# An attention and routed feed-forward layer on one core: two small transfers issued from ScalarE, and a new order of small steps on GpSimd

### What is the reference?

```python
h = layernorm(x) * (1 + ca) + sa
q, k, v = split_heads(h @ w_qkv.T + b_qkv)               # 16 heads of 8
write = exterior(h_prev @ w1_write.T, h @ w2_write.T)      # 6 numbers a head, divided by their norm
read = exterior(h @ w1_read.T, h @ w2_read.T)
logits = q @ k.T * 8 ** -0.5 + (read @ (write @ J6).T) * decay ** distance * past * bias_scale
x = x + ga * (softmax(causal(logits)) @ v @ w_out.T + b_out)
h = layernorm(x) * (1 + cb) + sb
w = softmax(top_2(h @ Wg))
x = x + gb * sum_e(w[e] * ((silu(h @ W1[e]) * (h @ W2[e])) @ W3[e]))
```

### Which lines change?

The transfers of the peaks into the queries are issued by ScalarE right behind the copy that makes them, not by SyncE. On GpSimd the split of the peaks and the last remainder of the dimensions (now in step 1 of the next iteration) come before the inverse deviation of the second norm, which itself moves from step 0 to step 1; the four scatters stand in steps 4, 5, 6 and 6 where they stood in 4, 5, 6 and 7; the first remainder of the dimensions moves from step 5 to step 6, behind the inverse deviation of the first norm. ScalarE casts the second part of the dimensions in step 7, not 6, and applies the second norm in step 2, not 1. SyncE stores the dimensions directly ahead of the lines. In iterations below 0 ("filling") the line products, the line values and the remainders run on VectorE in place of GpSimd; for that the helpers take the engine as an argument, with the same operations.

```diff
+
+        def crosses(eng, ops, jb):
+
+            wait(eng, used["lines"], jb)
+            wait(eng, crossed, jb - 1)
+            settle(eng, crosses_settled)
+            for n in range(2):
+                p1 = lines[:, n].rearrange("p t (i h) -> p t i h", h=H)
...
+
+        def line_values(eng, ops, jb):
+
+            wait(eng, root_squared, jb)
+            a0, a1 = newton
...
+            wait(eng, ready["lineT"], jb - 1)
+            ops.tensor_tensor(line_tok[:].rearrange("p (k t) r h -> p k t r h", k=2),
+                              cross_all.rearrange("p k t (r h) -> p k t r h", h=H),
+                              a0[:].rearrange("p (k t) h -> p k t h", k=2).unsqueeze(3).broadcast_to([P, 2, NT, 6, H]), ALU.mult)\
+              .then_inc(line_turn.sem, 1)
+
+        def decayed(eng, ops, jb):
+
+            wait(eng, used["lineT"], jb)
+            ops.tensor_tensor(
+                line_val[:, 2 * T:3 * T].rearrange("p (n k) -> p n k", n=2),
+                line_val[:, 0:2 * T].rearrange("p (n k) -> p n k", n=4)[:, 0:4:3, :],
+                v["line_decay"][:], ALU.mult).then_inc(line_decayed.sem, 1)
+
+        def line_remainder(eng, ops, jb):
+
+            wait(eng, line_high, jb)
+            ops.tensor_tensor(line_rest[:], line_val[:], line_part[:, 0, :], ALU.subtract).then_inc(line_rested.sem, 1)
+
+        def line_last(eng, ops, jb):
+
+            wait(eng, line_mid, jb)
+            ops.tensor_tensor(line_part[:, 2, :], line_rest[:], line_part[:, 1, :], ALU.subtract).then_inc(line_low.sem, 1)
+
+        def dim_remainder(eng, ops, jb):
+
+            wait(eng, dim_high, jb)
+            ops.tensor_tensor(dim_rest[:], dim_val[:], dim_part[:, 0], ALU.subtract).then_inc(dim_rested.sem, 1)
+
+        def dim_last(eng, ops, jb):
+
+            wait(eng, dim_mid, jb)
+            ops.tensor_tensor(dim_part[:, 2], dim_rest[:], dim_part[:, 1], ALU.subtract).then_inc(dim_low.sem, 1)
+
+        def filling(b):
+
+            return isinstance(b, int) and b < 0
+
...
@@ -567,6 +637,12 @@
                         half = slice(kq * P, kq * P + P)
                         spread(slots(par, kq, "raw"), line_part[:, :, kq * T:(kq + 1) * T], kq, lines_stored.sem)
                         spread(slots(par, kq, "decayed")[:, :, half], line_part[:, :, 2 * T + kq * P:2 * T + (kq + 1) * P], kq, lines_stored.sem)
+
+                def store_dims(jb, par):
+
+                    hold(dim_low, jb)
+                    for kq in range(2):
+                        spread(slots(par, kq, "dims"), dim_part[:, :, kq], kq, dims_stored.sem)
 
                 def load_rows(jb, par, half):
 
@@ -581,24 +657,13 @@
                     sp.dma_start(QF[par][0:RAW0, heads, :], kq_rows[par][1, 0:RAW0, heads, :]).then_inc(done, 16)
                     sp.dma_start(QI[par][RAW0:TOP, heads, :], kq_rows[par][1, RAW0:TOP, heads, :]).then_inc(done, 16)
 
-                def load_peaks(jb, par, half):
-
-                    hold(used[f"max{half}"], jb)
-                    sp.dma_start(QF[par][TOP:TOP + 3, 8 * half:8 * half + 8, :], peakT[half][:]).then_inc(peak_loaded[half].sem, 16)
-
                 def body(b, par):
                     if live(b + 1):
                         load_rows(b + 1, 1 - par, 1)
-                    if live(b):
-                        load_peaks(b, par, 1)
                     if live(b + 2):
+                        store_dims(b + 2, par)
                         store_lines(b + 2, par)
-                    if live(b + 1):
-                        load_peaks(b + 1, 1 - par, 0)
-                    if live(b + 2):
                         load_rows(b + 2, par, 0)
-                    if live(b + 3):
-                        store_dims(b + 3, 1 - par)
 
...
@@ -798,6 +863,8 @@
                             weigh(b, p + 1)
                         if p == 7 and live(b) and live(b + 1):
                             weigh(b + 1, 0)
+                        if filling(b):
+                            fill(b, p)
                         pb, pp = prescore(b, p)
                         if live(pb):
                             half, i = pp // 4, 2 * (pp % 4)
@@ -821,6 +888,20 @@
                         nc.vector.tensor_tensor(slot_at[:], B[:, 0:NT * E].rearrange("p (t e) -> p t e", t=NT),
                                                 v["ebase"][:].unsqueeze(1).broadcast_to([P, NT, E]), ALU.add)\
                           .then_inc(used["rank"].sem, 1)
+                def fill(b, p):
+
+                    if p == 0 and live(b + 2):
+                        decayed(dve, nc.vector, b + 2)
+                        dim_last(dve, nc.vector, b + 2)
+                    if p == 1 and live(b + 2):
+                        line_remainder(dve, nc.vector, b + 2)
+                        line_last(dve, nc.vector, b + 2)
+                    if p == 3 and live(b + 3):
+                        crosses(dve, nc.vector, b + 3)
+                    if p == 5 and live(b + 3):
+                        line_values(dve, nc.vector, b + 3)
+                        dim_remainder(dve, nc.vector, b + 3)
...
@@ -1009,6 +1090,10 @@
                         half = int(name[-1])
                         wait(act, peak_loaded[half], jb - 1)
                         nc.scalar.activation(peakT[half][:], B[0:24, 0:T], ACT.Copy, scale=-1.0).then_inc(done, 1)
+                        wait(act, used[name], jb)
+                        settle(act, act_settled)
+                        act.dma_start(QF[par][TOP:TOP + 3, 8 * half:8 * half + 8, :], peakT[half][:])\
+                           .then_inc(peak_loaded[half].sem, 16)
                     elif name == "res":
                         nc.scalar.activation(x_all[:, span(jb * T, T)], B[:, 0:T], ACT.Copy).then_inc(done, 1)
                     elif name == "attnT":
@@ -1057,6 +1142,8 @@
                             evacuate("v", b + 1, 1 - par)
                         if p == 4 and live(b):
                             heads_out(b, 0)
+                        if p == 1 and filling(b) and live(b + 2):
+                            line_second(b + 2)
                         small = [(name, off) for slot, _, name, off, bk in JOBS if slot == p and live(b + off)]
                         for name, off in small:
                             if name[:-1] != "head" and name not in ("route", "rank", "v", "norm2"):
@@ -1065,11 +1152,10 @@
                             wait(act, line_decayed, b + 2)
                             wait(act, lines_stored, b + 1)
                             nc.scalar.activation(line_part[:, 0, :], line_val[:], ACT.Copy).then_inc(line_high.sem, 1)
-                        if p == 1 and live(b - 2):
+                        if p == 2 and live(b + 2) and not filling(b):
+                            line_second(b + 2)
+                        if p == 2 and live(b - 2):
                             normalise(b - 2, shift2, rs2, nb2, xhat2, ready["norm2"], normed2)
-                        if p == 2 and live(b + 2):
-                            wait(act, line_rested, b + 2)
-                            nc.scalar.activation(line_part[:, 1, :], line_rest[:], ACT.Copy).then_inc(line_mid.sem, 1)
                         if p == 2 and live(b - 3):
                             wait(act, route_step, b - 3, 1)
                             wait(act, probs, b - 4)
@@ -1090,11 +1176,16 @@
                             nc.scalar.activation(root[:], norm_ln[:], ACT.Exp, scale=-0.5).then_inc(rooted.sem, 1)
                             wait(act, rooted, b + 3)
                             nc.scalar.activation(newton[0][:], root[:], ACT.Square).then_inc(root_squared.sem, 1)
-                        if p == 6 and live(b + 3):
+                        if p == 7 and live(b + 3):
                             wait(act, dim_rested, b + 3)
                             nc.scalar.activation(dim_part[:, 1], dim_rest[:], ACT.Copy).then_inc(dim_mid.sem, 1)
                         if p == 7 and live(b + 4):
                             normalise(b + 4, shift, rs1, nb1, xhat, ready["norm"], normed)
+
+                def line_second(jb):
+
+                    wait(act, line_rested, jb)
+                    nc.scalar.activation(line_part[:, 1, :], line_rest[:], ACT.Copy).then_inc(line_mid.sem, 1)
 
                 def normalise(jb, shift, rs, nb, xhat, read, done):
 
...
@@ -1121,38 +1212,40 @@
             def _(pool):
                 def body(b, par):
                     for p in range(8):
-                        if p == 0 and live(b + 2):
-                            decayed(b + 2)
-                        if p == 0 and live(b - 2):
-                            inverse_std(b - 2, var2, mv2, ve2, nm2, norm_step2, rs2, rstd2, nb2, shift2, normed2)
+                        if p == 0 and live(b + 2) and not filling(b):
+                            decayed(pool, nc.gpsimd, b + 2)
                         if p == 1 and live(b):
                             split_peaks(b, 1)
```

(91 more changed lines are left out.)

### What does the profiler show before the change?

One profiled execution on the slowest core, in us unless ns is written; L12 is line 12 of the kernel. 1 busy time (PEld: TensorE's weight loads), 2 busy tenths in 40 slices (PEclk: granted clock), 3 DMA queues, 4 the chain that ended last, 5 costly groups with the idle time before them and its releaser, 6 DMA issues. The chain is left out here.

```text
span 1244.7 us, 33824 instructions
## 1 busy us (share of the span) xinstructions
PE 991.3 (80%) x9409; PEld 778.6 (63%) x9410; DVE 911.8 (73%) x2382; ACT 726.1 (58%) x1612; POOL 849.5 (68%) x1493
## 2 busy tenths in 40 slices
PE   2348888888888888888888888888784299999967
PEld 2236666666666666666666666666663288878853
DVE  6027888988888888888888888898884455555547
ACT  2336676667666666766666677666544155555530
POOL 6566767888787787878778788877524166656550
PEclk9999999999999999999999999999996599999998
DMA  9156655555555555555555555454610433323229
GB/s 272 42 146 168 159 137 142 135 156 156 148 135 140 143 142 143 157 146 138 136 147 137 145 161 158 135 146 130 179 50 24 128 83 86 85 80 83 79 91 365
DMA packets 205989, 169.09 MB, mean 136 GB/s; under 512 B 56944, under 2 KB 183408, under 8 KB 205808
## 3 DMA queue, kind: packets, MB, share of 16 engines
q1 hardware_dynamic: 194400, 143.21, 42.7%
q0 software_dynamic: 8704, 18.04, 4.8%
q10 hardware_dynamic: 2832, 7.20, 1.6%
HBM read 90.81 MB, written 76.78 MB: 135 GB/s over the span
## 5 line engine op out<-in xcount | busy, mean ns | idle before, releaser
L807 DVE TENSOR_REDUCE peak<-pre 128x6 f32<-128x768 f32 x256 | 243.3, 950 | 80.0 <-PE pre L647 79.6
L1039 ACT ACTIVATE PT<-sc 128x768 f32<-128x768 f32 x256 | 206.8, 808 | 156.6 <-DVE sc L795 155.1
L632 PE MATMUL sc<-queries,KT 128*128 128x256 bf16 x512 | 142.5, 278 | 95.9 <-DMA queries<-peakT 47.7
L795 DVE TENSOR_TENSOR sc<-sc,tt 128x512 f32<-128x512 f32 x256 | 177.4, 693 | 40.1 <-PE sc L634 34.2
L1528 POOL DMA_INDIRECT yab<-y_out,xt x136 | 130.6, 960 | 106.6 <-issue 59.4
L828 DVE TENSOR_TENSOR tt<-inc,decay 128x512 f32<-128x512 f32 x256 | 174.0, 680 | 0.3 <-PE inc L621 0.3
L1210 POOL DMA_INDIRECT xg<-stage,slot_i x128 | 134.1, 1048 | 58.1 <-issue 38.8
L647 PE MATMUL pre<-causal,identb 128*128 128x256 bf16 x512 | 142.6, 279 | 0.0
L634 PE MATMUL sc<-identb,causal 128*128 128x256 bf16 x512 | 141.4, 276 | 0.0
L646 PE MATMUL pre<-KT,queries 120*128 120x256 bf16 x512 | 141.4, 276 | 0.0
L632 PEld LDWEIGHTS sc<-queries,KT 128*128 128x128 bf16 x512 | 50.0, 98 | 144.7 <-ACT PT L1039 72.3
(11 more groups left out here) (263 smaller groups left out, 2813.3 us busy)
## 6 DMA issues: line engine op xcount, KB each, us to landing
KT<-kq_rows SPq DMA_DIRECT2D x64, 480.0 KB
queries<-kq_rows SPq DMA_DIRECT2D x64, 336.0 KB
kq_rows<-dim_part SPq DMA_DIRECT2D x64, 192.0 KB, 2.2
kq_rows<-line_part SPq DMA_DIRECT2D x64, 144.0 KB
QI<-kq_rows SPq DMA_DIRECT2D x64, 144.0 KB
xt<-xg SPq DMA_DIRECT2D x136, 65.0 KB, 1.9
kq_rows<-dim_part SPq DMA_DIRECT2D x64, 128.0 KB, 2.2
kq_rows<-line_part SPq DMA_DIRECT2D x64, 96.0 KB
```

The source lines that it names most:

```text
L632: nc.tensor.matmul(sc[:, n, 0:T], KT[par][:, h, 0:P], QF[par][:, h, :], start=True, stop=False)
L795: nc.vector.tensor_tensor(diag, diag, tt[p % 2][:], ALU.add).then_inc(added.sem, 1)
L807: nc.vector.reduce_max(peak[half][:, i:i + 2, 0:3], pre[:, :, 0:3 * P].rearrange("p n (g k) -> p n g k", g=3), AX.X)\
L1039: nc.scalar.activation(PT[p % 4][:], sc[:, :, 0:3 * P], ACT.Exp).then_inc(exped.sem, 1)
```

### How long did it take before?

| what | before |
|---|---|
| time, median of 3 runs | 1251.67 us (1245.84 to 1256.09) |
| the profiled execution: time, span | 1246.53 us, 1244.7 us |
| busy share TensorE, VectorE, ScalarE, GpSimd | 80%, 73%, 58%, 68% |
| first and last start of an exponential of the attention loop | 96.8 us, 938.8 us |
| mean time of one such exponential (256 of them) | 808 ns |
| mean granted TensorE clock | 0.963 |

### What was predicted before the run?

Bound: a ring of TensorE, VectorE and ScalarE around one score buffer, VectorE the nearest limit. A net 1.2 us a batch times 32, about 38 us, plus 6 us in the filling gave 44 us: 1208 us, range 1172 to 1248 us.

### Faster or slower?

New time over old: 1.0435, so slower.

The change made the kernel slower: 1307.38 us, median of 10 runs (1296.46 to 1327.27), against 1250.59 us (1245.84 to 1256.09, 10 runs). The ratio is 1.0435, with a 95% interval of 1.0394 to 1.0476. Its first exponential of the attention loop starts at 94.9 us and its last at 1008.43 us; before it was 96.8 and 938.77 us. The stretch from the last exponential to the end of the span is 306.4 us after and 305.9 us before. So the time was lost in the attention loop.

The account below looks back on a forecast made before the run.

Parts of the forecast that it names:

- the peaks no longer share a queue with the row loads: Attention loop, TensorE held up by the peak transfer: moving the peaks' issue off SyncE was to gain 0.7 us a batch.
- GpSimd's waits: Attention loop, ScalarE held up by GpSimd: gains of 1.2 (lines), 0.8 (dimensions) and 0.2 us (normalisation) a batch.
- the wait of the decayed lines: Attention loop, ScalarE waiting for GpSimd's lines, 1.5 us a batch: should nearly vanish, counted as 1.2 us a batch.
- The wait for the remainder of the dimensions: Attention loop, ScalarE held up by GpSimd, 1.25 us a batch: second cast asked for one step later, gaining 0.8 us.
- ScalarE's longer step: Attention loop, peak issue and normalisation in one step: exponential perhaps 1.2 us later; longer ScalarE steps cost 1.7 us a batch.
- The forecast's rival on the slower side: Attention loop: ScalarE's own steps become the ring's limit, old waits only move; about 1 us a batch net, 1278 us; slower 0.09.
- The filling: Before the first exponential: products and remainders go to idle VectorE, halving some 4 us in each pass, about 6 us gained.

### Why was the prediction wrong?

The forecast was 1208 us and a gain; the kernel became slower by 57 us, at 1307 us.

**The main cause is that SyncE's row loads run into the peaks.** The peaks are the row maxima that the scores need, a transfer of 12 KB for each half of a batch's 8 steps; a row load brings 960 KB of keys and queries for half a batch. As long as SyncE issued both, the peaks of half 0 stood ahead of the row load of half 0 in its program, and that place held the load back: 1.48 us passed between the two, and the scores had their peaks 2.74 us after the issue. With the peaks on ScalarE nothing holds the load. Over batches 2 to 29 it goes out anywhere from 1.06 us ahead of the peaks to 2.19 us behind them. In the 15 batches in which it was ahead, the peaks landed 5.8 to 7.6 us after their issue; in 6 in which it followed within 0.27 to 0.42 us, 4.3 to 5.5 us; in the other 7, 2.2 to 2.3 us, as before. In one of the first kind the scores began 6.9 us after the issue of the peaks (489.20 to 496.06) and had waited 4.49 us. TensorE's waits for peaks rose from 47.7 to 86.0 us over the execution, and the step that first needs the peaks of half 0 became 2.76 us longer in each batch. Two runs show that this is the cause. With one wait added, so that the row load goes out only when the peaks have landed, the changed kernel took 1257.7 us, 0.7% more than the kernel before where the change had cost 4.4%. With the peaks back on SyncE and all else left as changed, it took 1254.9 us. And the issue by ScalarE put alone into the kernel before made it take 1289.9 us, 3.4% more than before.

**The step that failed: "the peaks no longer share a queue with the row loads", counted as a gain of 0.7 us a batch.** The wait at step 4 did go (the interval into it fell from 4.27 to 2.93 us), but not for the new queue. Before, a row load went out 1.8 to 4.7 us ahead of the peaks of half 1, and these landed 4.1 us after their issue on average; in the changed kernel none goes out within 8 us ahead of them, and they land in 2.2 us. With SyncE issuing the peaks again and all else as changed, no load is near them either, and they land in 2.2 us too. At step 0, where the scores' weights had waited 0.5 us a batch, a wait of 2.9 us arose (the interval rose from 3.28 to 6.04 us). A queue of their own did not carry the peaks past the load: with a row load 1.2 to 1.4 us ahead of them they landed 5.1 us after ScalarE's issue in one kernel (mean of 9 batches), and 5.4 us after SyncE's in another (mean of 25 batches), against 2.2 us with no load near. The Trainium skill states, in "DMA: Bandwidth & Descriptors", section "Issuing engines are not separate DMA queues", that transfers issued by the scalar, sync and gpsimd engines run on the same 16 DMA engines and interleave. The trace agrees as far as it shows this: in the 7 us that ended with the long wait the DMA engines were at 0.83 of their time and 216 GB/s. But there the peaks' first packet began only 4.4 us after the issue, against 1.4 us with no load near, so they were held up before any of them moved; what held them is not shown. What the forecast overlooked could be read in the diff: the two calls that left SyncE's program were also what held the row loads back.

**The gain from GpSimd's waits came in part, and was given back in later steps.** The forecast had 1.2 us a batch for the wait of the decayed lines. That wait went, and in the two kernels whose peaks of half 0 were not late (one wait added; peaks back on SyncE) step 0 to 1 fell from 4.12 to 2.61 us. But step 1 to 2 rose from 2.55 to 5.14 us (wait added) and 4.72 us (peaks on SyncE): the prescores of step 1 then wait for the row load, which is used 7.0 us after its issue. Before, the step in front was 1.5 us longer, and the prescores hardly waited for that load (0.8 us of waits in 400 us, against 12.9 with the peaks on SyncE). The wait for the remainder of the dimensions, for which 0.8 us a batch was counted, shrank only from 18.7 to between 11.9 and 15.1 us in 400 us, 0.2 to 0.5 us a batch. With the peaks back on SyncE a new wait of 1.5 us a batch came at step 4, for the later store of the dimensions. So a whole batch took 27.3 us in both kernels, 0.4 us more than before's 26.9. That the load's 7 us are all of the loss at step 1 to 2 is not shown: with SyncE's store of the dimensions put between the two row loads, so that these go out apart, the interval fell to no less than 4.03 us, but other transfers met in those kernels.

**ScalarE's longer step was sized about right.** A delay of 1.2 us was forecast for the step that now has the issue and the normalisation; it is 1.07 us (2.77 to 3.84 us). It takes both: with the issue alone put into the kernel before, the step took 3.07 us, and with the issue back on SyncE and the normalisation left in it, 2.87 us. A timeline of ScalarE after shows the step:

```profile
506.92 0.36 ACT L1092 ACTIVATE peakT<-bank 24x256 bf16<-24x256 f32 x1
507.38 0.74 ACTq L1095 DMA_DIRECT2D queries<-peakT  x1
508.16 0.84 ACT L1188 ACTIVATE line_part<-line_rest 96x768 bf16<-96x768 f32 x1 [0.89 <-POOL line_rest L585]
508.91 0.86 ACT L1196 ACTIVATE xhat<-x_all,nb,rs 128x128 f32 x2
509.69 0.46 ACT L1163 ACTIVATE egap<-top 128x1 f32<-128x1 f32 x2
510.06 0.78 ACT L1124 ACTIVATE PT<-sc 128x768 f32<-128x768 f32 x1
```

Of the 0.89 us of idle time, the issue takes 0.74 us. The exponential at 510.06 starts with no idle time before it: ScalarE is what it waited for. The forecast's rival on the slower side named ScalarE's own steps, at about 1 us a batch net and 1278 us; it had the direction, but not the cause: with the longer step still in it (3.85 us), the changed kernel with the one wait added took 1257.7 us.

**The filling gave less than forecast.** 6 us were counted; the first exponential starts at 94.9 us where it started at 96.8 us, 1.9 us sooner. In the five other kernels with the same filling it started 3.3 to 5.9 us sooner, so the term was too large, but only by a few us.

### What carries over to other kernels?

A transfer's place in an in-order program is also a brake on what stands behind it: before moving one to another engine, list what its waits held back, and ask what those transfers will then run into. Do not count on another issuing engine to carry a small, urgent transfer past a bulk load: place the bulk load behind the landing of the urgent one, as the one added wait did here for 50 of 57 us. And before counting a wait as gained, look at what the next step needs and how early it arrives; here that was a row load that used to arrive unnoticed, and no kernel with the new order became faster than the one before.

### What did the runs show of the hardware?

In the trace of after a long wait for data cost more than itself. TensorE worked 2.57 us of the 7 us up to 496 us, and the rest was the wait for the peaks; its granted clock was then 0.50 (the 1.2 GHz level) from 496 to 500 us, and the first score multiplication took 0.39 us where it took 0.28 us after a shorter wait of 2.24 us, at full clock. Over the steady part of the loop the mean granted clock was 0.94, against 0.99 before; in the changed kernel whose row load waits for the peaks it was 0.99 again. How much of the 57 us is the clock's was not measured apart from the waits.

The small transfer of peaks, 12 KB, landed 2.2 us after its issue with no row load near, from ScalarE or SyncE alike, and 5.8 to 7.6 us after it in the batches of the changed kernel in which a row load had gone out 0.4 to 1.1 us ahead. A row load that followed 0.27 to 0.42 us behind it still cost it about 2 us or more.
